# Own instruction orders for the first batch, the last two and the end; the last norm split over three engines; other load queues and stores part by part

## The diff under test

- Beginning: QKV weights and the small vector are loaded on ScalarE's DMA queue; TensorE no longer waits for all 14 weight loads (tables among them) before its first matmul. For batch 0, VectorE does the sine half of the rotation and the third bf16 part, which GpSimd did. Each part is stored when it is ready, and stack loads of k for the first quarter go out on ScalarE's queue.
- `sine` is a buffer of its own; before, the sine product shared `sq`.
- Batch 0, batches 1 to 5, batch 6 and batch 7 each have an order of their own on all engines. The gates and tile choices of batches 5 and 6, and the gathers of 4 and part of 5, lie in batch 7.
- End: the last norm is done for batches (0,1), (2,3), (4,5,6) and 7 instead of four pairs. For 4 to 6, ScalarE scales the directions (`spread`) and applies the norm (`normalised`), TensorE adds x and beta in PSUM (`end_sum`), VectorE does the adds and the gamma product, and each batch is stored by itself. Batch 7 alone is left for the last VectorE steps, and is stored in halves.

The diff, cut to its core:

```diff
-SPLINED = ((0, 4), (4, 6), (6, 8))
-CHUNKS = ((0, 2), (2, 4), (4, 6), (6, 8))
-PROJECTED, COPIED = (2, 5, 7, 8), (3, 5, 7, 8)
-PROJECTED_FIRST, COPIED_FIRST = (4, 6, 9, 12), (4, 8, 9, 13)
+CHUNKS = ((0, 2), (2, 4), (4, 7), (7, 8))
...
-        b4 = sq[:, :, :].rearrange("p t (k h d) -> p (t k) h d", k=2, h=H)
+        b4 = sine[:, :, :].rearrange("p t (k h d) -> p (t k) h d", k=2, h=H)
...
-            sp.dma_start(vec[:, :], vec_d.broadcast_to([P, NVEC])).then_inc(w_in, 16)
-            sp.dma_start(wqkv[:, :], wqkv_d).then_inc(w_in, 16)
...
+                def store(qk, r):
+                    rows = scratch[i, qk].rearrange("h d r t -> (h d) r t")[:, (Q_ROWS, K_ROWS)[qk][r], :]
+                    src = parts[:, qk, r, :].unsqueeze(1).broadcast_to([P, NP - r, T])
+                    sp.dma_start(rows, src).then_inc(scr_done, 16)
                 for qk in range(2):
+                    sp.wait_ge(p1_done, i * 2 + (qk + 1))
+                    store(qk, 0)
+                for qk in range(2):
+                    sp.wait_ge(p2_done, i * 2 + (qk + 1))
+                    store(qk, 1)
                     sp.wait_ge(parts_done, i * 2 + (qk + 1))
-                    rows = scratch[i, qk].rearrange("h d r t -> (h d) r t")
...
+                    if qk == 0 or later(i * NQ + j, 1):
+                        half_stacks(sp, i, j, qk)
...
-            for k, (lo, hi) in enumerate(CHUNKS):
-                if k < len(CHUNKS) - 1:
-                    sp.wait_ge(out_ready, k + 1)
-                for i in range(lo, hi):
-                    if k == len(CHUNKS) - 1:
-                        sp.wait_ge(last_ready, i - lo + 1)
-                    sp.dma_start(out_d[i].rearrange("(t p) d -> p t d", p=P), xs[:, i]).then_inc(out_done, 16)
-            sp.wait_ge(out_done, B * 16)
+            for i in range(B - 1):
+                if i < 4:
+                    sp.wait_ge(out_ready, i // 2 + 1)
+                else:
+                    sp.wait_ge(late_out, i - 3)
+                sp.dma_start(out_d[i].rearrange("(t p) d -> p t d", p=P), xs[:, i]).then_inc(out_done, 16)
+            for h in range(2):
+                sp.wait_ge(last_ready, h + 1)
+                sp.dma_start(out_d[B - 1, 2 * h * P:2 * (h + 1) * P].rearrange("(t p) d -> p t d", p=P),
+                             xs[:, B - 1, 2 * h:2 * (h + 1)]).then_inc(out_done, 16)
+            sp.wait_ge(out_done, (B + 1) * 16)
...
+            def end_sum(i):
+                pe.wait_ge(x1_done, i + 1)
+                pe.wait_ge(exp_done, B * NQ * SLOTS)
+                nc.tensor.matmul(end_bank(i), ident, xs[:, i].rearrange("p t d -> p (t d)"), start=True, stop=False)
+                beta = vec[:, V_BET:V_BET + D].unsqueeze(1).broadcast_to([P, TT, D])
+                nc.tensor.matmul(end_bank(i).rearrange("p (t d) -> p t d", d=D), ident, beta, start=False, stop=True)\
+                    .then_inc(base_ready, 1)
...
+            def body_7(exact):
+                for s in range(NQ * SLOTS):
+                    j = s // SLOTS
+                    if j < NQ - 1:
+                        bb, jj = 7, j + 1
                         if exact and s % SLOTS == 0:
                             maxima(bb, jj)
                         scores(bb, jj, s % SLOTS, exact)
+                    if s == 11:
+                        router_scores(6)
                     if s % SLOTS > 0:
+                        attend(7, j, (0, 2, 1, 3)[s % SLOTS - 1])
+                    if s == 0:
+                        pair_transposed(6, 1, on_done, 13)
+                    if s == 1:
+                        heads_transposed(6)
+                        output_projection(6)
+                    if s == 4:
+                        gather(4, 0)
+                    if s == 8:
+                        gather(4, 1)
+                    if s == 9:
+                        router_transposed(6, x1_done, 7)
                     if s == 13:
+                        hot_transposed(5)
+                    if s == 14:
+                        pair_transposed(7, 0, sc_copied, 7)
+                    if s == 15:
+                        gather(5, 0)
+                    if s == 19:
+                        pair_transposed(7, 1, on_done, 15)
             def last_ones():
+                gather(5, 1)
+                heads_transposed(7)
+                end_sum(4)
+                output_projection(7)
+                end_sum(5)
+                hot_transposed(6)
+                end_sum(6)
+                gather(6, 0)
+                gather(6, 1)
+                end_sum(7)
+                router_transposed(7, x1_done, 8)
+                router_scores(7)
+                hot_transposed(7)
+                gather(7, 0)
+                gather(7, 1, psC)
             pe.wait_ge(const_in, 16)
-            pe.wait_ge(w_in, 14 * 16)
             norm_transposed(0)
+            pe.wait_ge(wqkv_in, 16)
             for t in range(TT):
                 project(0, t)
...
+            act.dma_start(wqkv[:, :], wqkv_d).then_inc(wqkv_in, 16)
+            act.dma_start(vec[:, :], vec_d.broadcast_to([P, NVEC])).then_inc(vec_in, 16)
...
+            def spread(i):
+                act.wait_ge(mag_ready, 2)
+                for t in range(i * TT, (i + 1) * TT):
+                    direction = gotf[:, t, 4 * GRID + 1:TABW]
+                    ins = nc.scalar.activation(direction, direction, ACT.Copy, scale=mag[:, t:t + 1])
+                ins.then_inc(spread_out, 1)
+            def normalised(i):
+                act.wait_ge(slope_ready, 1)
+                for t in range(i * TT, (i + 1) * TT):
+                    ins = nc.scalar.activation(xff[:, t, :], xff[:, t, :], ACT.Identity, bias=lnrc[:, 5, t:t + 1],
+                                               scale=lnrc[:, 4, t:t + 1])
+                ins.then_inc(late_normed, 1)
...
+            act.wait_ge(scr_done, 6 * 16)
+            half_stacks(act, 0, 0, 1)
...
+            def add_spline(i):
+                dve.wait_ge(spread_out, i - 3)
+                ncv.tensor_tensor(xf[:, i], xf[:, i], got[:, i, :, 4 * GRID + 1:TABW], ALU.add).then_inc(y_ready, 1)
+            def slopes():
+                c = tiles_of(CHUNKS[2])
+                dve.wait_ge(r03, 3)
+                refine(mvc[:, c, 1], 1.0, EPS_LN, lnrc[:, 1, c], lnrc[:, :, c], nw3, 2)
+                dve.wait_ge(nw3, 3 * 2 + 3)
+                ncv.scalar_tensor_tensor(lnrc[:, 5, c], mvc[:, c, 0], -1.0, lnrc[:, 4, c], ALU.mult, ALU.mult)\
+                   .then_inc(slope_ready, 1)
+            def weigh(i):
+                dve.wait_ge(late_normed, i - 3)
+                gamma = vec[:, V_GAM:V_GAM + D].unsqueeze(1).broadcast_to([P, TT, D])
+                ncv.tensor_tensor(xf[:, i], xf[:, i], gamma, ALU.mult).then_inc(late_scaled, 1)
+            def add_base(i):
+                dve.wait_ge(late_scaled, i - 3)
+                dve.wait_ge(base_ready, i - 3)
+                ncv.tensor_tensor(xs[:, i], xf[:, i], end_bank(i).rearrange("p (t d) -> p t d", d=D), ALU.add)\
+                   .then_inc(late_out, 1)
...
+            def body_7(exact):
+                for j in range(NQ):
+                    if exact and j < NQ - 1:
+                        maxima(7, j + 1)
+                    if j == 0:
+                        normalise(6, 1)
+                        choose_cluster(5)
+                        residual(6)
+                        gates_start(5, 1)
+                        norm2_stats(6)
+                        choose_tile(5)
+                    if j == 1:
+                        norm2(6)
+                        norm3(0)
+                        end_stats(1)
+                    if j == 2:
+                        gates_start(6, 0)
+                        copy_pair(7, 0)
+                        choose_cluster(6)
+                        normalise(7, 0)
+                    if j == 3:
+                        copy_pair(7, 1)
+                        gates_start(6, 1)
+                        normalise(7, 1)
+                        choose_tile(6)
+            def last_ones():
+                residual(7)
+                norm3(1)
+                norm2_stats(7)
+                compress(1)
+                norm2(7)
+                splines(1)
+                add_spline(4)
+                end_stats(2)
+                add_spline(5)
+                add_spline(6)
+                gates_start(7, 0)
+                end_stats(3)
+                end_stats(4)
+                choose_cluster(7)
+                slopes()
+                gates_start(7, 1)
+                compress(2)
+                choose_tile(7)
+                weigh(4)
+                add_base(4)
+                weigh(5)
+                add_base(5)
+                weigh(6)
+                splines(2)
+                spline_out(3)
+                end_stats(5)
+                add_base(6)
+                centre(3)
+                finish(3)
...
+            copy_norm(1)
             head_sums(0, 1)
```

(264 more changed lines are left out.)

418 lines of the change are left out of this document (140 added, 278 removed).

## The computation

```python
# x: (8, 512, 128) f32; 16 heads of 8; 64 tiles of 8 clusters
x = x + attn(layernorm(x)); x = x + ffn(layernorm(x))

def attn(x):
    q, k, v = heads(x @ w_qkv.T)
    q, k = rope(rms_norm(q) * q_w), rope(rms_norm(k) * k_w)
    p = softmax(causal(q @ k.T * 8 ** -0.5))
    return merge(p @ v) @ w_proj.T

def ffn(xf):
    q = ternary(signatures)                           # +-1 beyond 0.3, else 0
    cluster = argmax(calibrate(xf @ sign(cluster_mean(q)).T))
    tile = cluster * 8 + argmax(calibrate(xf @ q.T) of that cluster)
    comp = tanh(gelu(xf @ compress_w1 + b1) @ compress_w2 + b2)
    hh = relu(einsum('ni,nig->ng', comp, spline_w1[tile]) + spline_b1[tile])
    mag = (hh * spline_w2[tile]).sum(-1) + spline_b2[tile]
    y = xf + mag * directions[tile] * output_scale
    return (y - mean(y)) / sqrt(var(y) + 1e-5) * norm_gamma + norm_beta
```

## Baseline

| | before |
|---|---|
| time, median of 3 runs | 373.04 us (371.99 to 373.82) |
| profiled execution, its own time | 373.42 us |
| its span | 371.6 us |
| TensorE busy (matmul) | 260.7 us, 70% |
| VectorE busy | 275.3 us, 74% |
| ScalarE busy | 245.8 us, 66% |
| GpSimd busy | 126.3 us, 34% |
| share of the span in the chain that ended last | PE 35%, DVE 30%, ACT 17%, issue 6%, POOL 5% |

### Its profile

One profiled execution on the slowest core, in us unless ns is written; L12 is line 12 of the kernel. 1 busy time (PEld: TensorE's weight loads), 2 busy tenths in 40 slices (PEclk: granted clock), 3 DMA queues, 4 the chain that ended last, 5 costly groups with the idle time before them and its releaser, 6 DMA issues.

```text
span 371.6 us, 6682 instructions
## 1 busy us (share of the span) xinstructions
PE 260.7 (70%) x2352; PEld 118.6 (32%) x2352; DVE 275.3 (74%) x869; ACT 245.8 (66%) x411; POOL 126.3 (34%) x116
## 2 busy tenths in 40 slices
PE   0731189689898989989989999987969774250200
PEld 0411033134333344425434444442514333130100
DVE  3586546463887888798788877887678658879996
ACT  1314188858897898888889979889887670270130
POOL 3032311032063024306404431572546252358440
PEclk9985569969999999999999999999989896555555
DMA  4602526405223411531431153154100001000211
GB/s 132 178 1 99 178 71 212 129 2 191 79 73 110 148 42 44 193 107 43 167 92 43 52 197 94 42 180 121 43 2 2 0 3 56 0 0 0 57 56 56
DMA packets 33943, 30.65 MB, mean 82 GB/s; under 512 B 3568, under 2 KB 31856, under 8 KB 33904
## 3 DMA queue, kind: packets, MB, share of 16 engines
q1 hardware_dynamic: 33904, 30.16, 26.3%
HBM read 15.46 MB, written 14.68 MB: 81 GB/s over the span
## 4 chain that ended last, share of the span: by engine, by line
PE 35%; DVE 30%; ACT 17%; issue 6%; POOL 5%; SPq 3%; DMA 2%; DVEq 0%; ACTq 0%; POOLq 0%
PE psO L476 11%; ACT pt L701 8%; PE psS L444 7%; PE psA L394 4%; PE psC L376 4%; PE psA L376 3%; PE psS L458 2%; PE psC L510 2%; ACT zqk L682 2%; PE psA L535 2%; ACT sq L683 2%; DVE xf L1268 1%; DVE st6b L982 1%; POOL xf L1530 1%; DVE cell L1165 1%
## 5 line engine op out<-in xcount | busy, mean ns | idle before, releaser
L701 ACT ACTIVATE pt<-psS 128x1024 f32<-128x1024 f32 x160 | 161.1, 1028 | 36.8 <-PE psS L458 36.3
L476 PE MATMUL psO<-pt,vaug 128*32 128x512 f32 (+3 forms) x1024 | 97.7, 455 | 0.0
L444 PE MATMUL psS<-stq,stk 48*128 48x256 bf16 (+3 forms) x512 | 68.1, 314 | 23.4 <-DMA stk<-stacks 14.9
L1459 POOL TENSOR_TENSOR sq<-zn,swt 128x512 f32<-128x512 f32 x16 | 24.8, 1569 | 116.6 <-DVE zn L1045 116.6
L444 PEld LDWEIGHTS psS<-stq,stk 48*128 48x128 bf16 x512 | 20.3, 95 | 80.8 <-issue 34.9
L458 PE MATMUL psS<-sooner_b,later_b 64*128 64x256 bf16 (+1 forms) x320 | 44.7, 259 | 0.0
L1467 POOL TENSOR_TENSOR parts<-rest,parts 128x512 bf16<-128x512 f32 x16 | 18.5, 1158 | 52.3 <-DVE parts L1071 52.3
L394 PE MATMUL psA<-wqkv,xnT 128*128 128x384 f32 x52 | 24.5, 553 | 7.2 <-ACT vaug L685 4.9
L476 PEld LDWEIGHTS psO<-pt,vaug 128*32 128x32 f32 x1024 | 20.5, 109 | 26.4 <-issue 24.7
L1475 POOL TENSOR_TENSOR line<-u,const 128x224 f32<-128x224 f32 x16 | 14.9, 934 | 31.6 <-DVE u L1154 30.9
L1032 DVE TENSOR_REDUCE rr<-sq 128x64 f32<-128x512 f32 x16 | 10.8, 682 | 14.2 <-ACT vaug L685 14.2
(11 more groups left out here) (169 smaller groups left out, 521.3 us busy)
## 6 DMA issues: line engine op xcount, KB each, us to landing
stacks<-parts SPq DMA_DIRECT2D x16, 384.0 KB, 2.7
stq<-stacks SPq DMA_DIRECT2D x64, 96.0 KB, 2.2
stk<-stacks SPq DMA_DIRECT2D x64, 96.0 KB, 2.3
stacks<-parts SPq DMA_DIRECT2D x16, 256.0 KB, 2.9
xs<-x SPq DMA_DIRECT2D x8, 256.0 KB, 4.2
stacks<-parts SPq DMA_DIRECT2D x16, 128.0 KB, 2.8
out<-xs SPq DMA_DIRECT2D x8, 256.0 KB, 2.5
wqkv<-w_qkv_t SPq DMA_DIRECT2D x1, 192.0 KB, 4.0
```

The costliest lines, as they stand in the source:

```text
L444: nc.tensor.matmul(bank[:, at:at + T - kb * P], stk[64 * hh:64 * hh + depth, j, gg, kb * P:(kb + 1) * P], stq[64 * hh:64 * hh + depth, j, ...
L476: ins = nc.tensor.matmul(psO[32 * c:32 * c + VW, m % 2, kb * P:T], vaug[:, b % 3, kb, at:at + VW], pt[:, j % 2, u * SW + off:u * SW + off ...
L701: nc.scalar.activation(pt[:, j % 2, s * SW:(s + 1) * SW], psS[:, (j * SLOTS + s) % 2, :], ACT.Exp).then_inc(exp_done, 1)
L1459: ins = ncg.tensor_tensor(b4[:, :, :, a:a + half], z4[:, :, :, c:c + half], sw[:, :, :, a:a + half].broadcast_to([P, 2 * TT, H, half]), AL ...
```

## Forecast, written ahead of the run

It took TensorE to bound the middle, a chain of small steps and transfers the beginning, and VectorE the end. Gains of 9 + 4 + 2 + 2 + 7 = 24 us gave 349 us, range 338 to 361.

## Measured

The edit saved 10.4% of the run time.

The kernel took 334.72 us (median, 332.61 to 335.47) beside 372.59 us before on the same chip: ratio 0.896, 95% interval 0.893 to 0.900.

What follows compares the result with a forecast made beforehand.

Steps and rivals of the forecast that it cites:

- The end: Last stage: VectorE's work, less what leaves and plus what comes in, with the output copy moved ahead, gains 7 us.
- VectorE is busy 9.55 us of 10, so its work there is the time: End: VectorE bounds it; gates, cluster and tile choice (8 us), half-pair (3), norm (2) leave, 8 us come in.
- the half that leaves: End: half of the last pair leaves VectorE's work, 3 us.
- Little idle time on TensorE: Batches 1 to 5: TensorE has little idle time, so the gain is 2 us.
- Batch 0: Batch 0: TensorE busy 5.22 us of 10, chain passes through VectorE's late copy of the attention output; gain 4 us.
- Batches 6 and 7: Attention of batches 6 and 7: gates and a tile choice move into idle gaps; gains 2 us at most.
- the gaps near 300 us: Near 300 us TensorE (5.24 us) and VectorE (6.39 us) are half idle; gates and a tile choice move in.
- The beginning: Start: table wait 3.5 us, rotation and third parts on VectorE 2 us, stores and stack loads 3.5 us; 9 us.
- dropping the wait for the tables: Beginning: TensorE's first matmul waited for the table load ending at 10.7 us; without it about 3.5 us less.
- stores and queues: Beginning: five other stores no longer right before the last scratch store, stack loads on two queues; about 3.5 us.
- whatever is done: Beginning: the last scratch store lands 4.19 us after its issue in any case.
- The feared slowing of batch 7 and of the end by new ScalarE pieces: Batch 7's attention held back, VectorE waiting for ScalarE at the end: 15 us each, 378 us; slower: 0.04.

## Afterwards

### Why the prediction was right in direction and too small

- **Main cause of the measured time, missed in the prediction: VectorE stands still beside GpSimd.** An instruction of VectorE with two inputs in SBUF, or a simple `tensor_scalar` or cast, that starts while GpSimd runs a tensor operation ends just after it. Such instructions took 33.0 us more than the same ones undisturbed before, 19.1 us of that beside GpSimd's spline, gamma, beta and sum operations of the last norm; after, 10.6 us and 2.7 us. With these operations cut to one column and nothing else changed, the old kernel took 357.9 instead of 373.3 us, and VectorE's busy time fell from 275.3 to 256.1 us. With the last norm of batches 4 to 6 given back to GpSimd (the lines of batch 7 first), the new kernel took 343.7 instead of 334.7 us. The Trainium skill states this in "SBUF — State Buffer", section "SBUF: two separate sides": the two engines share a port pair that is "an exclusive lock, not a bandwidth split"; a VectorE instruction in a two-port mode takes it, or one with two SBUF inputs against a GpSimd operation that reads SBUF, and whichever engine starts first has it for its whole instruction. The traces agree: `step<-u,const` took 2.48 instead of 0.42 us beside a GpSimd operation of 2.34 us, a reduce beside another kept its 0.42 us.
- **The end: 7 us predicted, 14.1 measured.** The step that failed is "VectorE is busy 9.55 us of 10, so its work there is the time". It counted which pieces leave VectorE (13 us and the output copy) and which enter (8 us), at durations that held the standing time already, and left what moves off GpSimd at no price. VectorE was held 14.6 us in the end before and 3.5 us after, 11.1 us less, and cutting GpSimd's last-norm operations alone shortened the old end by 11.5 us. What the rest of the change is worth there stays open: no run moved the router work of batches 5 and 6 alone. With it moved but the last norm of batches 4 to 6 on GpSimd the end took 66.7 us, against 70.9 before and 56.9 after, but VectorE was held 18.0 us in it, more than before. One predicted term can be seen: with one batch instead of two in the last group, the stretch from the last spline magnitude to the end took 8.3 instead of 12.6 us, where 3 us were predicted for the half that leaves.
- **Batches 1 to 5: 2 us predicted, 8.3 measured.** "Little idle time on TensorE" was mis-sized. From batch 2 to 5 TensorE waited 6.5 us before and 1.7 us after; the largest part before, 3.5 us in three batches, was for ScalarE's copy of the projection. The old order put back in these batches alone brought back the same waits, made batches 1 to 5 7.0 us longer and the kernel 5.5 us slower (340.2 us). So it is the order, not the buffer of the sine or the earlier stores.
- **Batch 0: 4 us predicted, 5.3 measured, and the mechanism was right.** TensorE waited 4.8 us for VectorE's late copy of the attention output. The old order put back in batch 0 alone brought back the wait and cost 5.3 us (340.1 us).
- **Batches 6 and 7: at most 2 us predicted, 5.7 measured.** The step that failed: pieces were to fill the gaps near 300 us, and nothing there was to get shorter. VectorE was held 8.1 us in these batches before and 1.5 us after. Cutting GpSimd's last-norm operations alone made them 4.5 us shorter, so most of the gain hangs on these operations; whether by the holding or by their own 8.3 us in the chain that ended last is not shown. The rest was not tried.
- **The beginning: 9 us predicted, 4.6 measured.** The 3.5 us for dropping the wait for the tables came to 0.25 us. The wait had held TensorE for 2.84 us, but x of batch 0 landed at 6.62 instead of 4.18 us, and its norm became the last thing waited for. With the wait put back the new kernel took the same 334.8 us.
- **The beginning, the other terms.** From the first matmul to the end of batch 0's rotation it took 15.8 instead of 16.8 us. From there to the first score matmul it took 12.7 instead of 16.9 us, 4.3 us less before rounding, but not only by stores and queues, as predicted: 1.7 us of it is ScalarE, which before copied batch 1's projection first (27.7 to 30.7 us), held back until the rotation of batch 0 had read `sq`, the buffer that its sine product shared. That the last scratch store lands 4.19 us after its issue "whatever is done" was wrong: it took 2.30 us after. Against that, the last k stack load that TensorE waited for took 3.98 instead of 2.37 us, and the first exponential came 0.9 us later behind the first score matmul. In the six traces with the new beginning, the one with the wait put back among them, the first exponential starts between 39.3 and 41.2 us, so these terms are good to about 1 us.
- The feared slowing of batch 7 and of the end by new ScalarE pieces did not come: VectorE's two waits for ScalarE's scaled directions and gathered rows are 2.0 us each.

### What to carry to other kernels

Where VectorE bounds a stage, GpSimd's elementwise work in it is not free: here 36.4 us of it held VectorE for 19.1 us. Give it to ScalarE or TensorE if they idle, or lay it beside other work of VectorE: the 22.8 us that GpSimd kept in the kernel after held it for only 2.7 us. Compare one instruction's mean time between stages: a two-input operation that takes several times its shortest time next to a GpSimd row is held. When a wait is dropped, look when the second-last thing arrives, in the new kernel's order of loads and not the old one's.

### What the runs showed of the hardware

- The holding is not seen as a wait in the profile: it stands in the busy time of VectorE. Where an instruction started inside a GpSimd tensor operation and was held, it ended 0.02 to 0.55 us behind that operation's end (55 cases in the kernels before, after and with the last norm back on GpSimd, lines first, counting those that would have ended inside it). Batch-norm statistics, reduces, reciprocals and instructions with an input in PSUM were never held in them.
- It goes the other way as well: GpSimd's `line<-u,const` at 140.0 us of the kernel before, started 0.01 us behind VectorE's 1.23 us sum of the rotation, took 1.64 us; undisturbed it takes 0.57 us. On average it took 934 ns before and 573 ns after.
- Earlier is not always kept. In the kernel after, TensorE's granted clock fell to half twice in batch 6 (228.9 to 232.4 and 242.6 to 246.0 us), and batch 6 took 32.6 us instead of the 30.1 of before. With the old order in batch 0 or in batches 1 to 5 the clock stayed full there, and batch 6 took 29.6 and 30.3 us. So 2 to 3 us of what those orders gain is given back. The kernel before has two such stretches too, in batch 7 (274.7 to 278.1 and 291.7 to 295.2 us), where the kernel after has the full clock. Windows of the kernel after:

```profile
225.00:230.00 5.00, 3.44 (x34) 1.59 (x34) 2.76 (x7) 4.43 (x5) 4.63 (x4) 0.89 0.69 233
...
240.00:245.00 5.00, 4.33 (x38) 1.38 (x40) 4.64 (x14) 4.55 (x6) 0.52 (x1) 0.76 0.29 82
```
